# First pair of heads: queries, keys and values copied on chip by POOL instead of stored and loaded

## The edit

The first unit's blocks are copied on chip by POOL from where they were computed (w8, v_st) to the buffers that attention reads; the loads of these blocks from memory are gone, and the stores stay, since the later units load from memory. On POOL each copy stands ahead of the store of the same block, and the store of values waits for the copy of values. The dictionary B is made earlier in the program and gets one more entry.

```diff
+        if s == 0:                                   # v_evict, every second chunk
+            B["first"][("v", kc // 2)] = G(lambda g: g.tensor_copy(
+                vsl[0][:, kc // 2 * 256:(kc // 2 + 1) * 256],
+                v_st[j][:, 0:256]), tk, 0.4)
+            tk.append(B["first"][("v", kc // 2)])
         A["v_free"][j] = dma("g", lambda g: g.dma_start(
...
         dst = s_k[s] if which == "k" else s_q[s]     # a_tail
+        if s == 0 and (which == "k" or b == 0):
+            to = ksl[0][:, b * QB:(b + 1) * QB] if which == "k" else qsl[0][:]
+            B["first"][(which, b)] = G(lambda g: g.tensor_copy(
+                to, wt[:, 0:QB]), [fin], 0.5)
         A["w8_free"][wi] = dma("g", lambda g: g.dma_start(
...
         sl = i % 2                                   # emit_loads
+        if i == 0:
+            B["ld"][i] = ({}, B["first"][("q", 0)], {})
+            return
         tq = dma("y", lambda y: y.dma_start(
             out=qsl[sl][:], in_=s_q[s][pr, :, qb * QB:(qb + 1) * QB]),
             "qsl%d" % sl, [A["qst"][(s, qb)], B["qk"].get(i - 2)])
-        if i == 0:
-            B["ld"][i] = ({}, tq, {})
-            return
...
         for b in range(NQB):                         # first_pair
-            while (0, b, "k") not in A["done"]:
+            while ("k", b) not in B["first"]:
                 yield 0.2
-            B["ld"][0][0][b] = dma("y", lambda y, b=b: y.dma_start(
-                out=ksl[0][:, b * QB:(b + 1) * QB],
-                in_=s_k[0][0, :, b * QB:(b + 1) * QB]), "kfirst%d" % b,
-                [A["kst"][(0, b)]])
+            B["ld"][0][0][b] = B["first"][("k", b)]
             while (0, b) not in A["vblk"]:
                 yield 0.2
-            B["ld"][0][2][b] = dma("y", lambda y, b=b: y.dma_start(
-                out=vsl[0][:, b * QB:(b + 1) * QB],
-                in_=s_v[0][0, :, b * QB:(b + 1) * QB]), "vfirst%d" % b,
-                A["vblk"][(0, b)])
+            B["ld"][0][2][b] = B["first"][("v", 2 * b + 1)]
```

More of the change, by code:

```diff
@@ L388, in build_nc @@
          "bh_busy": {0: False, 2: False}}
+    B = {"exp": {}, "pv": {}, "pvg": {}, "g": 0, "qk": {}, "evac": {}, "ld": {},
+         "tr": {}, "attn_free": None, "att_store": {}, "att_done": set(), "blk": {},
+         "ast_free": [None, None], "af_free": [None] * 2, "pairs": 0,
+         "dsb_free": [None] * 2, "first": {}}
     lnA = {"xtok": {}, "at": 0.0, "done": 0}
@@ L899, in a_tails @@
             yield 0.5
[L902 to L905, removed]
     def pair_of(i):
```

## The computation

```python
# x: (16, 2048, 1024); 16 heads of 64
def fc(x, z, r, c):                      # queries and keys: Poincare fully connected layer
    lam = 2.0 / (1.0 - c * jnp.sum(x * x, axis=-1, keepdims=True))
    z_norm = jnp.maximum(jnp.linalg.norm(z, axis=0), EPS)
    inner = x @ (z / z_norm)
    v = 2.0 * z_norm * jnp.arcsinh(lam * inner * jnp.cosh(2 * r) - (lam - 1.0) * jnp.sinh(2 * r))
    w = jnp.sinh(v)
    return w / (1.0 + jnp.sqrt(1.0 + jnp.sum(w * w, axis=-1, keepdims=True)))

def attn(x):
    Q, K, V = fc(x, z_q, b_q, 1.0), fc(x, z_k, b_k, 1.0), x @ w_v.T + b_v
    scores = einsum('bhqd,bhkd->bhqk', heads(Q), heads(K)) / 8
    return merge(einsum('bhqk,bhkd->bhqd', softmax(scores), heads(V)))

x = x + layernorm(attn(layernorm(x)))
x = x + layernorm(ffn(layernorm(x)))     # gated channel mix with token shift, three 1024x1024 weights
```

## Baseline

| what | value |
|---|---|
| time, median of 3 | 1718.28 us (1717.45 to 1718.31) |
| profiled execution, its own time | 1717.01 us |
| its span, slowest core (core 4) | 1715.5 us |
| spans of all cores | 1702.8 to 1715.5 us |
| PE busy | 1497.5 us (87%) |
| ACT busy | 1392.6 us (81%) |
| DVE busy | 1142.2 us (67%) |
| POOL busy | 169.0 us (10%) |
| chain that ended last | PE 73%, ACT 9%, DVE 7%, DMA 6% |

### One profiled run, no edit

How to read it: one execution, slowest core, us unless ns; L and a number is a source line. 1 busy time by engine, 2 the same in 40 slices (tenths; PEclk the granted TensorE clock), 3 DMA queues, 4 the chain that set the end, 5 groups by cost and what they waited for, 6 DMA issues and landing times.

```text
span 1715.5 us, 30412 instructions; the slowest of 8 cores (1702.8 to 1715.5 us)
## 1 busy us (share of the span) xinstructions
PE 1497.5 (87%) x11944; PEld 521.3 (30%) x12155; DVE 1142.2 (67%) x2217; ACT 1392.6 (81%) x1347; POOL 169.0 (10%) x244
## 2 busy tenths in 40 slices
PE   1469979999999989858999999999999999999974
PEld 0234423323333333212333223323232322233342
DVE  2798858888866675566688538636735744665586
ACT  1567859989999999877888998999999999998432
POOL 1101010011000000020011101001100100110011
PEclk9789989989999999868999999999999999999987
DMA  8763264454332223872564535534543542552012
GB/s 167 139 131 105 83 176 135 113 140 100 122 110 63 87 81 69 182 203 76 160 201 131 142 93 148 148 110 131 137 117 106 137 147 87 147 155 87 7 37 86
DMA packets 165049, 205.76 MB, mean 120 GB/s; under 512 B 109488, under 2 KB 118704, under 8 KB 164912
## 3 DMA queue, kind: packets, MB, share of 16 engines
q1 hardware_dynamic: 144736, 141.61, 31.4%
q0 software_dynamic: 20176, 62.20, 12.9%
HBM read 142.23 MB, written 49.28 MB: 112 GB/s over the span
## 4 chain that ended last, share of the span: by engine, by line
PE 73%; ACT 9%; DVE 7%; DMA 6%; issue 3%; SPq 0%; POOL 0%; DVEq 0%; another core or an unknown queue 0%; ACTq 0%
PE p_fil L519 28%; PE psc L958 16%; PE p_att L989 14%; PE p_den L997 6%; PE psc L519 5%; ACT pt L974 5%; PE p_att L519 1%; PE p_den L519 1%; DMA xn_fm<-xn_tm 1%; DMA c_att<-s_att 1%; DMA xa<-x 1%; DVE w L560 1%; ACT bh L703 1%; DMA attn_tm<-af 1%; ACT bh L707 1%
## 5 line engine op out<-in xcount | busy, mean ns | idle before, releaser
L974 ACT ACTIVATE pt<-psc 128x1024 bf16<-128x1024 f32 x1024 | 1017.4, 1027 | 151.7 <-PE psc L962 134.3
L958 PE MATMUL psc<-qsl,ksl 64*128 64x512 bf16 x1024 | 403.6, 396 | 47.0 <-ACT pt L974 21.7
L962 PE MATMUL psc<-qsl,ksl 64*128 64x512 bf16 x1024 | 404.4, 396 | 0.0
L989 PE MATMUL p_att<-pt,vsl 128*32 128x512 bf16 x4096 | 324.7, 394 | 26.6 <-ACT pt L974 19.3
L958 PEld LDWEIGHTS psc<-qsl,ksl 64*128 64x128 bf16 x1024 | 94.6, 93 | 453.1 <-issue 452.6
L997 PE MATMUL p_den<-pt,ones_bf 128*32 128x512 bf16 x2048 | 205.6, 390 | 0.0
L519 PE MATMUL p_fil<-xn_fm,w 128*128 128x512 bf16 x724 | 189.0, 390 | 10.2 <-DVE w L560 3.5
L519 PE MATMUL p_fil<-c_xk,w 128*128 128x512 bf16 (+1 forms) x431 | 114.2, 378 | 18.9 <-DVE c_xk L1304 11.2
L1178 POOL TENSOR_TENSOR c_sm<-c_sm,cst 128x1 f32<-128x1 f32 x96 | 64.4, 671 | 666.1 <-DVE c_sm L1176 641.7
L1060 DVE CAST dsb<-p_den 128x512 bf16<-128x512 f32 x64 | 44.1, 690 | 114.3 <-PE p_den L997 114.2
L519 PE MATMUL p_fil<-w,c_ka 128*128 128x512 bf16 x378 | 106.5, 381 | 5.7 <-issue 3.3
(11 more groups left out here) (193 smaller groups left out, 1882.0 us busy)
## 6 DMA issues: line engine op xcount, KB each, us to landing
ksl<-s_k SPq DMA_DIRECT2D x63, 512.0 KB, 4.4
vsl<-s_v SPq DMA_DIRECT2D x63, 512.0 KB, 5.2
xa<-x SPq DMA_DIRECT2D x32, 512.0 KB, 4.8
c_x<-x SPq DMA_DIRECT2D x32, 512.0 KB, 6.3
out<-c_x POOLq DMA_DIRECT2D x32, 512.0 KB, 3.1
s_k<-w POOLq DMA_DIRECT2D x8, 1024.0 KB, 6.7
s_v<-v_st POOLq DMA_DIRECT2D x16, 512.0 KB, 3.9
s_q<-w POOLq DMA_DIRECT2D x8, 1024.0 KB, 5.5
```

The source lines that it names most:

```text
L958: T(lambda t: t.matmul(reg[:, 0:512], ksl[sl][0:64, c * 128:(c + 1) * 128], qsl[sl][0:64, :], start=True, stop=True, skip_group_check=True ...
L962: tok = T(lambda t: t.matmul(reg[:, 512:1024], ksl[sl][64:128, c * 128:(c + 1) * 128], qsl[sl][64:128, :], start=True, stop=True, skip_gro ...
L974: B["exp"][g] = S(lambda s: s.activation(pt[g % NPT][:], psc[g % 2][:], AF.Exp, scale=0.125), [B["q"][g], B["pvg"].get(g - NPT, A["pt_free ...
L989: T(lambda t, c=c, g=g, k=k: t.matmul(p_att[k * 32:(k + 1) * 32, :], vsl[sl][:, c * 128 + k * 32:c * 128 + (k + 1) * 32], pt[g % NPT][:, ( ...
```

## Expected

The prediction took TensorE to bound the rest of attention. The second pair's 6.9 us earlier start, less some 2 us for slower matmuls, gave a net gain of about 5 us: 1713 us, range 1706 to 1721.

## Timing with the edit

The edit saved 0.99% of the run time.

| what | before | after |
|---|---|---|
| time, median of 5 | 1718.31 us | 1704.58 us |
| ratio, 95% interval | | 0.9901 (0.9888 to 0.9915) |
| profiled execution, its own time | 1717.01 us | 1700.65 us |
| span of the slowest core | 1715.5 us (core 4) | 1699.1 us (core 5) |
| spans of all cores | 1702.8 to 1715.5 us | 1690.5 to 1699.1 us |

Part of the busy time of PE differs because the trace of before lacks some matmul records of its core 4.

A forecast was written before the change was run, and what follows sets the result against it.

The forecast's parts named there:

- the one from the first unit to the whole: From the start of attention onward: TensorE, the bound for the rest of attention, passes the net 5 us to the end.
- a less lucky order costs 10 us: Attention or tail: changed estimates reorder later filler matmuls and normalisations, ending at 1723 us; slower by over 0.2% had 0.15.
- both waits on the first unit's keys: Start of attention: two TensorE waits of scores on the load of keys, 9.7 us, would both be removed.
- the stall move to the second unit's load: Stall moves from the first pair's thirteenth chunk to the second's first, whose keys still load from memory after the store.
- the second unit would begin 6.9 us sooner: Second pair's first scores: keys landing at 250.8 (244.4 + 1 + 5.4), against 257.7 before; 6.9 us gained.
- the old 11.0 us from the store's issue to the next load: Fourth block of keys: store issued at 233.43, second pair's load at 244.43; the forecast kept this, adding one copy.
- one copy costs 1 us on POOL: POOL, ahead of the store: the copy delays the store and the second pair's load by an estimated 1 us.
- 2 us would be given back: Second pair: matmuls after the new wait may run at 0.58 us instead of 0.39, costing some 2 us.

## Looking back

### Why the prediction was wrong

Forecast were 1713 us and a gain of 5 us; measured were 1704.58 us and, by the ratio, a gain of 17.0 us.

**The main cause of the measured gain**, where it goes beyond the forecast, is an instruction order that the change shifted by way of the scheduler's estimates, over 400 us after the place that it edits. With the copies in place, the step from the old order to the new one took the ratio from 0.9969 to 0.9901: 11.7 of the 17.0 us. The part of it that was found is where the projections hand over to the feed-forward part. There the old order had VectorE wait 12.4 us for a load (the attention rows of the first feed-forward block) ahead of the scaling of a projection block; TensorE waited 12.3 us for that scaling, with the scores of attention behind it. The new order puts the scaling first. Of the 13.0 us by which the median core gains in the profiled executions, 10.9 us lie in the two units around this place. In the kernel before, with the copies left out, moving only those statistics behind the scaling gave a ratio of 0.9915, 14.6 us (interval 10.5 to 18.7 us); in the changed kernel, moving the first of them ahead of it cost 8.1 us, and 8.9 us of the gain stayed. So this place is worth about half of the gain or more, and not all of it; what the copies gave themselves is told below. Nor was all of the 12.3 us won: with the scaling first, TensorE waits 2.7 to 6.2 us there for the keys of a later unit, on all eight cores.

**The step that failed** is the one from the first unit to the whole: that the shift of the later order could be left out of the sum, and was worth naming only as a harm ("a less lucky order costs 10 us ... and the kernel ends at 1723 us"). The reordering was named, but as a risk on one side. It acted on both: it put the start of attention 9.9 us later and took 10.9 us out of the hand-over. The start follows the order and not the path: with loads kept and the new order it is 11.0 us late. The trace of before held the hand-over in plain sight: a single wait of 12.3 us on TensorE at 734 to 746 us, the longest of attention there, which a reordering could remove.

**The size of the edit itself was right as a sum by luck, and wrong in its terms.** With the copies and the old order kept on TensorE, VectorE and ScalarE the kernel took 1712.82 us, ratio 0.9969: 5.3 us, against the 5 us forecast. Two terms were too small, a gain and a loss, and their errors nearly cancel.
- That both waits on the first unit's keys would go, and the stall move to the second unit's load: right. That kernel's second unit waits 1.4 us for its keys on core 7, and the two waits of 9.7 us together are gone.
- That the second unit would begin 6.9 us sooner: it began 10.3 us sooner in the median of the cores (255.2 to 244.9). The sum took over the old 11.0 us from the store's issue to the next load; they became 5.4 us on core 7, where no load was issued beside the store any more.
- That one copy costs 1 us on POOL: a 128x512 copy took 0.61 to 0.67 us in the traces.
- That 2 us would be given back, by matmuls of 0.58 instead of 0.39 us behind the wait: 6.0 us were given back in the second unit (30.9 us against 24.9 us). On core 7 TensorE waits 2.1 and 1.9 us for VectorE there and ScalarE 5.1 us, and the granted clock, 1.00 (2.4 GHz) in 245 to 252 us with TensorE busy for 4.6 of these 7 us, is 0.66 in 252 to 258 us, part of it at 1.2 GHz. That VectorE's own queue now set the pace is read from these waits, and was not tried by itself.

**With the new order** the path is worth more: the changed kernel's ratio of 0.9901 stands against 0.9976 for the same order with loads from memory, a difference of 0.0075, 12.9 us. In this order the second unit gives nothing back (26.2 us with the copies, 26.8 us with the loads). The new order alone, with loads, gave 4.1 us: it wins at the hand-over and loses 11.0 us ahead of attention, where TensorE waits 5.2 us for the normalisation of a block of x and its granted clock is lower (0.89 in 160 to 190 us, 1.00 before). That this loss belongs to the order is shown: it is there with the copies and without them, and absent from the kernel that has the copies in the old order (first scores at 225.2 us against 223.4 us). So order and path do not add up: 4.1 and 5.3 us alone, 17.0 us together.

The profiled execution of before was a good one for its median core: it ended at 1708.2 us, against 1711.6 us in the median of 19 executions. After, it ended at 1695.2 us, and so it did in the median of three. So the median core gains some 16 us, close to the 17.0 us of the slowest, and the 3 us that the profiled pair lacks were not placed.

### What to carry to other kernels

Where a program's order comes from estimated times, an edit is two changes, one of the data's path and one of the order of everything behind it. Keep the estimates while the path changes, and change them while the path stays, before the gain is put down to either. And read the single long waits of the whole trace before such an edit: here one number that moved one group of statistics was worth nearly as much as the edit.

An in-order engine should not be given an instruction that waits for a load ahead of ready work that another engine needs. The Trainium skill, "TensorE: Matmul & The Clock Gate", section "Architectural detail: the array is 16× 32×32, not 1× 128×128", calls VectorE's queue strictly first in, first out; the trace agrees, since a scaling of 0.74 us stood behind a wait of 12.4 us that wasn't its own.

### What the runs showed of the hardware

A store of 1 MB landed 5.2 to 6.5 us after its issue on all cores of the three kernels with copies. In the kernel before it took 8.9 to 11.0 us, with five loads issued within 1.3 us of it (two of 512 KB, three of 128 KB), and in the two other kernels with loads 7.0 to 11.3 us. That the loads slowed it is read from their times; it was not tried alone, nor which of them did.

POOL's copies of one shape, 128x256, took from 0.40 to 1.33 us. In the changed kernel the slow ones are those that begin while VectorE runs an operation on two inputs of 128x2048. All 32 of these copies (four on each of the eight cores) ended 0.25 to 0.26 us behind that operation, whether they began 0.15 us into it and took 1.32 us, or 0.80 us into it and took 0.68 us. Two lines of core 5 after show one such pair:

```profile
145.90 1.22 DVE L721 TENSOR_TENSOR w<-w,bh 128x2048 bf16<-128x2048 bf16 x1
146.04 1.32 POOL L630 COPY vsl<-v_st 128x256 bf16<-128x256 bf16 x1
```
